# Six local attention layers: the root of the head lengths from a logarithm and an exponential on ScalarE with one Newton step, and the gate and feedforward products spread over five steps

## The diff under test

Four things are done in the local stage.

1. The root: DVE keeps the clamp (`dve_clamp`, at the end of its steps 1 and 5). ACT makes the guess a step later, at the end of its steps 2 and 6, as Ln and then Exp with scale -0.5 (`act_root`). DVE does one Newton step of three operations two steps after the clamp, at the end of its steps 3 and 7 (`dve_exact`). The half of unit n+1 is now done in steps 1 to 3 instead of in step 5.
2. The diagonal tile `dg` moves from DVE's step 0 to the end of ACT's step 7, two Identity activations with a scale per partition.
3. The fills: `third` from late 0 to early 1, `linear` from early 1 to early 2, `ones` from late 1 to late 2, `out` from early 2 to late 3 (behind `project`, which stays early 3). DVE's operations follow: gated linear at step 2, scaled at the front of step 3 and fed at the front of step 4, both ahead of the row maximum. The affine activation moves to ACT's step 3.
4. ACT's exponentials of step 1 are done in step 2, ahead of step 2's own; in step 1 ACT does the Gelu of `third` in their place, and then loads the table that is named there (`preload_act_table_set`), which is also loaded once at the start.

```diff
         if p == 0 and unit(n - 3):
             early.append(("gates", n - 3, "gelu", 3 * (n - 3) + 1))
-            late.append(("third", n - 3, "gated", 3 * (n - 3)))
         if p == 1 and unit(n - 3):
+            early.append(("third", n - 3, "gated", 3 * (n - 3)))
+        if p == 2 and unit(n - 3):
             early.append(("linear", n - 3, "gated", 3 * (n - 3) + 2))
-        if p == 1 and unit(n - 2):
+        if p == 2 and unit(n - 2):
             late.append(("ones", n - 2, "scaled", n - 2))
-        if p == 2 and unit(n - 3):
-            early.append(("out", n - 3, "fed", 2 * (n - 3) + 1))
         if p == 3 and unit(n - 1):
             early.append(("project", n - 1, "added", 2 * (n - 1) + 1))
+        if p == 3 and unit(n - 3):
+            late.append(("out", n - 3, "fed", 2 * (n - 3) + 1))
...
+            if key == "third":
+                nc.scalar.preload_act_table_set("natural_log_exp_and_others")
+    def act_exp(s):
+        act.wait_ge(S("bounded"), s)
+        act.wait_ge(S("divided_pool"), s - 2)
...
+    def act_root(s):
+        m, half, first, last = root_of(s - 1)
+        x, y = lengths[m % 2][:, 0, first:last], lengths[m % 2][:, 1, first:last]
+        act.wait_ge(S("clamped"), roots.index((m, half)))
+        nc.scalar.activation(y, x, ACT.Ln).then_inc(act.link(), 1)
+        act.settle()
+        nc.scalar.activation(y, y, ACT.Exp, scale=-0.5).then_inc(S("guessed").up(), 1)
...
+            if p == 2 and 0 <= s - 1 < STEPS:
+                act_exp(s - 1)
+            if p == 1:
+                for key, u, _, _ in early:
+                    act_fill(key, u)
+            elif 0 <= s < STEPS:
+                act_exp(s)
+            if p != 1:
+                for key, u, _, _ in early:
+                    act_fill(key, u)
...
+            if root_of(s - 1):
+                act_root(s)
+            if p == 7 and 0 <= n - 1 < UNITS:
+                f = n - 1
+                act.wait_ge(S("inverse"), roots.index((f + 3, 0)))
+                act.wait_ge(S("ones"), f - 1)
+                for i in range(2):
+                    last = nc.scalar.activation(dg[:, i, :], c("ident"), ACT.Identity, scale=lengths[(f + 3) % 2][:, 1, i:i + 1])
+                    last.then_inc(S("diagonal").up() if i else act.link(), 1)
...
+    def dve_clamp(s):
+        m, half, first, last = root_of(s)
+        x = lengths[m % 2][:, 0, first:last]
...
+        ts(x, x, 1e-24, None, ALU.max).then_inc(S("clamped").up(), 1)
+    def dve_exact(s):
...
+        dve.wait_ge(S("guessed"), roots.index((m, half)))
+        tt(t, x, y, ALU.mult).then_inc(dve.link(), 1)
+        dve.settle()
+        stt(t, t, -0.5, y, ALU.mult, ALU.mult).then_inc(dve.link(), 1)
+        dve.settle()
+        stt(y, t, 1.5, y, ALU.add, ALU.mult).then_inc(S("inverse").up(), 1)
...
-            dve_root(s)
+            if root_of(s):
+                dve_clamp(s)
+            if root_of(s - 2):
+                dve_exact(s - 2)
```

More of the change, by code:

```diff
@@ L3226, in act_fill @@
                     S("gelu").up(), 1)
+            if key == "third":
[3 more added lines that the diff above has]
+        act.wait_ge(S("divided_pool"), s - 2)
+        for h in range(2):
+            for j in range(2):
+                last = nc.scalar.activation(E[s % 2][:, 2 * j + (h ^ j), :], scores(s)[:, h, 64 * j:64 * j + 64], ACT.Exp,
+                                            bias=small[s % 4][:, 0, 2 * h + j:2 * h + j + 1])
+        last.then_inc(S("exped").up(), 1)
+    def act_root(s):
[5 more added lines that the diff above has]
+        nc.scalar.activation(y, y, ACT.Exp, scale=-0.5).then_inc(S("guessed").up(), 1)
     def act_program():
@@ L3292, in dve_rope, with root_of @@
         tt(r[:, :, hd:], src[:, :, 0:hd], bc(sine[:, hd:], hd), ALU.mult).then_inc(S("roped").up(), 1)
-    def root_of(m, half):
-        return 2 * m + half if m < UNITS else UNITS + m
-    def dve_root(s):
+    def root_of(s):
         n, p = divmod(s, 8)
-        m, half = (n + 1, 1) if p == 5 else (n + 2, 0)
+        m, half = (n + 1, 1) if p == 1 else (n + 2, 0)
         f = m - 3
[L3303 to L3306, removed]
+        if p not in (1, 5) or not (0 <= m < UNITS or (half == 0 and 0 <= f < UNITS)):
+            return None
+        return (m, half) + ((34, 66) if half else (0 if f >= 0 else 2, 34 if m < UNITS else 2))
+    roots = [root_of(s)[:2] for s in steps if root_of(s)]
+    def dve_clamp(s):
+        m, half, first, last = root_of(s)
+        x = lengths[m % 2][:, 0, first:last]
         if m < UNITS:
@@ L3309, in dve_root @@
         if half == 0:
-            dve.wait_ge(S("var_out"), f)
-        ts(x, x, 1e-24, None, ALU.max).then_inc(dve.link(), 1)
+            dve.wait_ge(S("var_out"), m - 3)
+        ts(x, x, 1e-24, None, ALU.max).then_inc(S("clamped").up(), 1)
+    def dve_exact(s):
+        m, half, first, last = root_of(s)
+        x, y, t = (lengths[m % 2][:, j, first:last] for j in range(3))
+        dve.wait_ge(S("guessed"), roots.index((m, half)))
+        tt(t, x, y, ALU.mult).then_inc(dve.link(), 1)
         dve.settle()
-        ts(y.bitcast(U32), x.bitcast(U32), 1, 0xFFFFFFFF, ALU.logical_shift_right, ALU.bitwise_xor).then_inc(dve.link(), 1)
+        stt(t, t, -0.5, y, ALU.mult, ALU.mult).then_inc(dve.link(), 1)
         dve.settle()
[L3315 to L3323, removed]
+        stt(y, t, 1.5, y, ALU.add, ALU.mult).then_inc(S("inverse").up(), 1)
     def dve_program():
@@ L3336, in dve_program @@
                 dve_rope(a)
+            if p == 3 and 0 <= n - 2 < UNITS:
+                f = n - 2
+                dve.wait_ge(S("ones"), f)
+                dve.wait_ge(S("centered"), f)
+                dve.wait_ge(S("up"), 3 * f - 1)
+                tt(fed, xc, room_of("ones", f)[:, 0:SEQ], ALU.mult).then_inc(S("scaled").up(), 1)
+            if p == 4 and 0 <= n - 3 < UNITS:
+                f = n - 3
+                bank = room_of("out", f)
+                dve.wait_ge(S("down"), f)
+                dve.wait_ge(S("added"), 2 * f + 1)
+                stt(low(f), bank[0:64, 0:SEQ], weight(f, "b2")[0:64], low(f), ALU.add, ALU.add).then_inc(S("fed").up(), 1)
+                stt(high(f), bank[64:P, 0:SEQ], weight(f, "b2")[64:P], high(f), ALU.add, ALU.add).then_inc(S("fed").up(), 1)
             if 0 <= s < STEPS:
@@ L3347, in dve_program @@
                 nc.vector.reciprocal(total, total).then_inc(S("inverted").up(), 1)
[L3348 to L3354, removed]
             if p == 1 and 0 <= n - 3 < UNITS:
@@ L3364, in dve_program @@
                     last.then_inc(S("gated").up(), 1)
[L3365 to L3377, removed]
             if p == 3 and 0 <= n - 1 < UNITS:
```

9 lines of the change are left out of this document (6 added, 3 removed).

## What the kernel has to compute

```python
def l2norm(t): return t / max(norm(t), 1e-12)
q, k, v = split(shift_tokens(x) @ Wqkv)
q, k = l2norm(q) * qs, l2norm(k) * ksc        # one length per token and head
q, k = rotate(q), rotate(k)
x = softmax(q k^T within the window and the one before) v @ Wo + x
y = shift_tokens(x)
xn = (y - mean) / sqrt(var + 1e-05) * g + b    # one variance per token
a, gate = split(xn @ W1 + b1)                  # 341 columns each
x = a * gelu(gate) @ W2 + b2 + x
```

## Baseline

| what | value |
|---|---|
| median of 3 runs | 4156.1 us (4151.62 to 4159.03) |
| profiled execution, its own time | 4156.27 us |
| its span in the trace | 4154.8 us |
| busy, share of the span | PE 77%, PEld 49%, DVE 68%, ACT 52%, POOL 35% |
| mean granted TensorE clock | 0.926 of full speed |

### Its profile

How to read it: one execution, slowest core, us unless ns; L and a number is a source line. 1 busy time by engine, 2 the same in 40 slices (tenths; PEclk the granted TensorE clock), 3 DMA queues, 4 the chain that set the end, 5 groups by cost and what they waited for, 6 DMA issues and landing times.

```text
span 4154.8 us, 102703 instructions
## 1 busy us (share of the span) xinstructions
PE 3208.4 (77%) x41309; PEld 2044.0 (49%) x41309; DVE 2843.3 (68%) x7872; ACT 2177.6 (52%) x5408; POOL 1447.6 (35%) x1443
## 2 busy tenths in 40 slices
PE   6978847277768797675888888888888888888886
PEld 4644536223235464452555555555555555555554
DVE  6466575467965545996777777777777777777763
ACT  4234433265533323784666665665666666666663
POOL 0110013345720000003555555554545555554540
PEclk9989978788889898896999999999999999999996
DMA  1000015400000000001010010011011011001010
GB/s 50 1 5 1 1 34 149 131 14 0 0 5 2 1 1 27 1 2 36 22 27 20 20 56 20 20 48 27 20 29 47 20 25 50 20 20 28 20 23 17
DMA packets 50442, 108.08 MB, mean 26 GB/s; under 512 B 7361, under 2 KB 17473, under 8 KB 48177
## 3 DMA queue, kind: packets, MB, share of 16 engines
q1 hardware_dynamic: 47440, 96.33, 8.5%
q0 software_dynamic: 2528, 5.18, 0.7%
HBM read 52.27 MB, written 5.18 MB: 14 GB/s over the span
## 4 chain that ended last, share of the span: by engine, by line
PE 40%; DVE 30%; ACT 12%; issue 6%; POOL 3%; DMA 1%; POOLq 0%; SPq 0%; ACTq 0%; DVEq 0%
PE psum L401 6%; PE psum L3093 4%; PE psum L3177 4%; PE psum L406 4%; PE psum L1145 3%; DVE scratch L3289 3%; DVE xnT L3394 3%; PE psum L1998 3%; PE psum L3087 2%; PE psum L1199 2%; PE psum L3164 2%; PE psum L3149 2%; DVE scratch L3292 2%; DVE scratch L3291 2%; PE psum L3121 1%
## 5 line engine op out<-in xcount | busy, mean ns | idle before, releaser
L3434 POOL TENSOR_TENSOR scratch<-scratch 128x512 f32<-128x512 f32 x384 | 487.2, 1269 | 875.6 <-DVE scratch L3292 875.6
L3177 PE MATMUL psum<-weights,scratch 128*128 128x512 f32 x768 | 434.9, 650 | 196.7 <-ACT y L3242 189.8
L406 PEld LDWEIGHTS psum<-table,scratch 128*128 128x128 f32 (+1 forms) x2284 | 286.3, 146 | 301.3 <-issue 223.1
L3265 ACT COPY scratch<-psum 128x512 f32<-128x512 f32 x384 | 224.9, 586 | 374.8 <-PE psum L406 374.3
L406 PE MATMUL psum<-table,scratch 128*128 128x128 f32 (+1 forms) x2284 | 373.0, 285 | 47.5 <-DVE scratch L2699 11.8
L3242 ACT ACTIVATE y<-psum 128x512 f32<-128x512 f32 x384 | 229.3, 597 | 329.3 <-DVE scratch L3292 328.9
L3447 POOL TENSOR_TENSOR scratch<-scratch,xnT 128x512 f32<-128x512 f32 x384 | 400.9, 1044 | 0.0
L3289 DVE TENSOR_TENSOR scratch<-psum,xnT 128x512 f32<-128x512 f32 x384 | 263.6, 686 | 66.1 <-PE psum L3177 53.9
L3339 DVE TENSOR_REDUCE scratch<-psum 128x4 f32<-128x256 f32 x384 | 160.6, 418 | 198.9 <-PE psum L3149 198.9
L3177 PEld LDWEIGHTS psum<-weights,scratch 128*128 128x128 f32 x768 | 129.5, 195 | 265.2 <-ACT y L3242 232.2
L3394 DVE TENSOR_REDUCE xnT<-y 128x8 f32<-128x512 f32 x384 | 257.3, 670 | 2.7
(11 more groups left out here) (524 smaller groups left out, 7764.0 us busy)
## 6 DMA issues: line engine op xcount, KB each, us to landing
scratch<-scratch SPq DMA_DIRECT2D x96, 256.0 KB, 3.2
scratch<-experts_dram SPq DMA_DIRECT2D x47, 384.0 KB, 4.0
scratch<-scratch SPq DMA_DIRECT2D x96, 128.0 KB, 3.2
weights<-layer_dram SPq DMA_DIRECT2D x6, 1357.0 KB, 9.3
weights<-layer_dram SPq DMA_DIRECT2D x6, 1356.5 KB, 6.1
scratch<-scratch SPq DMA_DIRECT2D x96, 64.0 KB, 2.9
weights<-gqa_dram SPq DMA_DIRECT2D x2, 1738.5 KB, 8.6
results_dram<-scratch SPq DMA_DIRECT2D x11, 256.0 KB, 4.0
```

The source lines that it names most:

```text
L406: return self.nc.tensor.transpose(out, src, self.c("ident")[0:k, 0:k])
L3177: mm(raw_bank(a), window(m)[:, i * P:i * P + P], weight(m, "wqkv")[:, at:at + 512], start=True, stop=True).then_inc(S("rows_made").up(), 1)
L3434: gtt(out, out, sines, ALU.add).then_inc(S("rope_sum").up(), 1)
```

## On the chip

New time over old: 0.947, so faster.

The kernel after takes 3933.7 us (median of 4 runs, 3932.06 to 3934.57) against 4153.9 before (4 runs): a ratio of 0.947, 95% interval 0.9453 to 0.9486. That is 5.3% faster, where 4.8% was forecast (3958 us). The profiled execution took 3932.06, with a span of 3930.7.

What follows compares the result with a forecast made beforehand. PE's unchanged 36.75 us a unit plus waits, caused by DVE's root and bank 1, bound the kernel. Waits of 3.9 make 40.65 against 44.93: 184 over 43 units, 10 and 4 at the ends, 4156 - 198 = 3958 us (3900 to 4050).

Steps and rivals of the forecast that it cites:

- The walk: Following PE through one unit from step 5 and pricing each remaining wait: 3.9 us a unit, against 7.68 before.
- Step 7: PE's raw product waits for ACT's square, behind V copy and Ln and Exp: 0.5 us (0.3 to 0.8).
- Step 1: PE's values product waits for the last copy of ACT's delayed step 0: 1.2 us (0.9 to 1.5).
- Step 2: PE waits 0.5 us behind ACT's Gelu, table load and copies, then 0.5 (0 to 0.9) before `ones`.
- Step 3: `project` waits for bank 1, until DVE's scaled product behind lengths and rotation is done: 0.5 us.
- Step 4: `center` waits for fed on DVE, behind additions, lengths, Newton step and rotation: 0.4 to 0.5 us.
- PE's work: PE's busy time in a steady unit, 36.75 us, taken as the same before and after the change.
- The 10 for the start: Gain in the first three units, from steps 5 to 7 and step 0's wait: some 3 us each, 10 in all.
- the rule: Trainium skill's drain of about 1380 ns per table switch: step 2's first wait 1.38 longer, sum 4017 us; not adopted.
- the first rival: ACT's chain from step 6 to step 2 binds more: 2 us more a unit, 4044 us; chance 0.20.
- PE did not become full: Rival that the waits of steps 2 to 4 vanish, 2.1 us a unit less: 3868 us; chance 0.09.
- The repeated loads: Rival that one table doesn't serve Ln and Exp: seven loads a unit, 5.3 us more, 4186 us; chance 0.06.

Runs made afterwards that it cites:

- the spread alone: Fills, DVE's operations and ACT's exponentials at their new steps, but old root and diagonal on DVE, against the kernel before: 4156.3 us, ratio 1.0010.
- the root on DVE: The kernel after, but the whole root stays on DVE, split over clamp and exact steps, with no Ln and Exp on ACT: 4098.1 us.
- the three moves: The kernel after with diagonal on POOL, step 1's exponentials at the end of ACT's step 1, ACT's step 6 root ahead of the V copy: 3871.9 us.
- the earlier copies: The three moves, plus in ACT's step 0 the Gelu table loaded behind the exponentials and both copies ahead of the Gelus: 3852.2 us.
- the root alone: New root and diagonal on ACT, with fills, DVE's operations and exponentials at their old steps, against the kernel before: 3976.5 us, ratio 0.9572.
- the diagonal moved: The kernel after, but POOL makes the diagonal tile at the end of its step 0 instead of ACT in step 7: 3917.1 us.
- the exponentials moved: The kernel after, but ACT does step 1's exponentials at the end of its step 1, behind the copies, not in step 2: 3892.9 us.

## Afterwards

### Why the prediction was right

**The cause.** The walk held that only PE's waits change and that root and bank 1 cause them. The two kernels with one part each bear that out at the upper clock: 44.43 a unit before, 41.34 without the root's waits, 43.26 without most of bank 1's, 40.09 without either. What the prediction did not say is that the spread alone gains no time, because the lower clock takes it back.

**The sum of the waits.** 3.9 forecast, 3.87 measured (unit 26). Step 7: 0.5 against 0.36; Ln and Exp cost ACT 0.40 in all, from 3016.26 to 3016.66, not 0.5. Step 1: 1.2 against 1.48, since step 0 is shorter on PE than I took it (3.68, not 4.0). Step 2: 0.5 and 0.5 against 0.72 and 0.31. Step 3: 0.5 against 0.38. Step 4: 0.5 in the sum against 0.62. The 0.2 for small waits: none. The six waits came where they were forecast, with errors of up to 0.3 each; that the errors cancel is luck. Nor do all six follow from the walk's own figures: the first wait of step 2 is 2.7 - 2.4 = 0.3 there, step 3's 2.3 - 1.7 = 0.6, step 4's 4.5 - 4.2 = 0.3, where 0.5 each went into the sum. ACT's 2.7 in step 2 was right (2.68, from 2987.44 to 2990.12); PE took 2.0 and not 2.4.

**PE's work.** This term was mis-sized: 36.75 forecast as unchanged, 36.21 measured, and it makes up nearly all of the difference between the forecast unit, 40.65, and the measured one, 40.08. The busy time counts the end of the last instruction ahead of a wait. `gates` lasts 1.13 in a row of the timeline, but the raw product behind it starts after 0.97 if nothing holds it:
```profile
2981.13 1.13 PE L3114 MATMUL psum<-weights 128*128 128x256 f32 x4
2982.10 1.02 PE L3178 MATMUL psum<-weights,scratch 128*128 128x512 f32 x2
```
With fewer waits fewer such ends are counted. The unit of the earlier trace rows has eight waits, this one six; two ends of about 0.16 make 0.3 of the 0.54, an estimate from these rows. Where the rest lies was not found.

**The clock.** No stretch of units 3 to 45 shows the lower clock any more; before there were 14 such stretches, 47.8 us in all, in 14 units of 45.96 against 44.44 in the other 29. That is the 0.50 which the prediction put down to the clock. The forecast that waits under 1.5 leave it up held for this kernel, with 1.48 in step 1; with the root on DVE (1.72 there) 24 stretches show it. That it held is no rule, as two other versions show (below).

**The small terms.** 184 for the 43 units were 207: 0.54 us of the unit above. The 10 for the start were at most 19.6, of which 3.6 lie before the first mask product (at 1954.33 instead of 1957.93). Part of the rest is the clock, which the 10 left out: in units 0 to 2 the kernel before has 23.0 us at the lower level, the kernel after none. The 4 for the end were a loss of 2.7.

**The drain of the table load.** By the rule the first wait of step 2 would have been 1.9; it is 0.72, and the copy starts at the load's end:
```profile
2987.48 0.47 ACT L3226 ACTIVATE weights<-psum,weights 85x256 f32<-85x256 f32 x1 [0.62 <-PE psum L3119]
2987.97 1.28 ACT L3229 ACT_TABLE_LOAD   x1
2989.26 0.58 ACT L3288 COPY scratch<-psum 128x512 f32<-128x512 f32 x1
```
From the end of Gelu (2987.95) to the start of the copy (2989.26) are 1.31, of which the load takes 1.28; there is no room for the 1.38 that the Trainium skill, "ScalarE: Activation LUTs", section "What ACT_TABLE_LOAD costs", adds. The row was right, the rule not, at this place. That one set serves Ln and Exp, as the Trainium skill has it ("ScalarE: Activation LUTs", "Table sets: the hidden batching unit"), is shown: 48 loads with the set named, none of them between Ln and Exp.

**The rivals.** ACT's chain did bind a little more in step 1, as the first rival had it, by 0.3 and not by 2. PE did not become full; the three moves and the earlier copies go that way, to 38.13 a unit. The repeated loads came when the table was not named.

### What to carry to other kernels

Walk the bounding engine through one period and price only its waits. Then look at the clock: a change that takes out waits can still gain no time, where the waits that it leaves or makes bring the lower level (the fills alone). When a function moves to ACT, look which table it is served from and name the one that serves its neighbours too; here the kernel without it takes 7.9% longer (1.0221 to 0.9469 of before). An engine's short idle time ahead of a transfer or a product is a place for work that stands in a queue behind it elsewhere: the three moves, one of them onto POOL, gave another 1.4% (0.9337 to 0.9469).

### What the runs showed of the hardware

A wait costs more than its length when the clock falls in it or behind it: 1.5 us a unit in the kernel before (2.29 in step 6), 0.57 with the root on DVE (1.72 in step 1). Over units 3 to 45 the kernel after, the root alone and the versions with the diagonal moved, the exponentials moved and all three moves show no stretch at the lower of the two levels, 1.2 GHz. The fills alone show 54 and no table named 65, each in or behind a wait of 1.5 to 3.1. But the length of one wait doesn't decide alone. Without a named table a wait of 1.49 in step 1 is followed by the lower level in 19 units; in the kernel after the wait of 1.48 at the same place is in none of 43. And the last version, with shorter waits in the steady unit than after, shows three such stretches. They lie in the units in which POOL makes the tables of a new layer's rotation, one unit in eight; DVE's rotation waits for them there, and the raw product of step 1 with it. PE behind a wait of 0.63 and, after 1.8 us of work, one of 1.30:
```profile
2175.71 0.67 PE L3165 MATMUL psum<-y,scratch 64*64 64x32 f32 x32 [0.63 <-ACT y L3293]
...
2178.85 2.08 PE L3178 MATMUL psum<-weights,scratch 128*128 128x512 f32 x2 [1.30 <-ACT y L3264]
```
```profile
2178.60:2182.00 3.40, 3.15 (x8) 1.95 (x9) 2.91 (x8) 2.29 (x5) 2.49 (x3) 0.50 0.02 5
```
The granted clock of this stretch is 0.50, and the raw product takes 2.08 instead of 1.02. Five units have these two waits; in two of them the clock stays up. What decides was not settled.

A small operation on DVE takes 0.97 instead of 0.19 us while POOL works on SBUF. The Newton step of step 7 in the kernel after, DVE first and then POOL:
```profile
3017.91 0.26 DVE L3351 TENSOR_TENSOR xnT<-xnT 128x34 f32<-128x34 f32 x1
3018.20 0.97 DVE L3353 SCALAR_TENSOR_TENSOR xnT<-xnT 128x34 f32<-128x34 f32 x1
```
```profile
3018.07 1.04 POOL L3477 TENSOR_TENSOR scratch<-scratch,xnT 128x512 f32<-128x512 f32 x1
```
It ends at 3019.17, just behind POOL's 3019.11; in step 3, with POOL idle, it takes 0.19. Both hold in all 43 units. The clamp is held too: 0.87 in step 5, with POOL at work, and 0.18 where it is done at the end of DVE's step 1 with POOL idle. The Trainium skill, "SBUF — State Buffer", section "Who interferes with whom", says that a DVE instruction with two inputs in SBUF contends with a GpSimd instruction that reads SBUF, and that the later one is blocked; the trace agrees. No run here took POOL's work away to test it.
